# Attention scores by a transpose and two DMAs in place of a matmul and a wide copy

**Trace summary.** The page is one execution under the profiler, slowest core; times in us unless marked ns, Lnnn a source line. Parts: engine busy times, 40 slices in busy tenths (PEclk is TensorE's granted clock), DMA queues, the critical chain, the costliest instruction groups (busy, mean ns, idle before and its releaser), DMA issues.

```text
span 535.8 us, 21922 instructions
## 1 busy us (share of the span) xinstructions
PE 453.9 (85%) x9940; PEld 424.1 (79%) x9940; DVE 467.2 (87%) x876; ACT 366.3 (68%) x867; POOL 79.3 (15%) x56
## 2 busy tenths in 40 slices
PE   1669999999989986885787988989979799999995
PEld 0459888988889876774687988989869688988885
DVE  3798999999987789898779999999698989999982
ACT  1655999999994654456654565663667689888962
POOL 2101101111011234222221001111101202222000
PEclk9978999999999999899798998989998899999998
DMA  7500000000000000000000000000000000000000
GB/s 252 225 2 4 3 4 2 4 3 4 2 4 2 4 2 2 2 3 1 1 3 1 1 3 1 3 1 1 2 1 4 2 23 22 4 24 22 23 32 33
DMA packets 3708, 9.88 MB, mean 18 GB/s; under 512 B 1056, under 2 KB 1056, under 8 KB 3104
## 3 DMA queue, kind: packets, MB, share of 16 engines
q1 hardware_dynamic: 2560, 4.26, 2.2%
q10 hardware_dynamic: 1056, 4.23, 2.1%
HBM read 6.39 MB, written 2.10 MB: 16 GB/s over the span
## 4 chain that ended last, share of the span: by engine, by line
DVE 45%; ACT 22%; PE 22%; issue 4%; POOL 0%; ACTq 0%
ACT below L788 11%; PE acc L998 6%; PE acc L1001 6%; DVE rden L480 5%; DVE hits L397 4%; DVE hits L405 3%; PE pj L940 3%; PE acc L1006 3%; DVE cent L311 3%; DVE low L450 3%; DVE lnsum L303 3%; DVE rest L442 3%; DVE var L318 2%; DVE smb L339 2%; DVE att L492 2%
## 5 line engine op out<-in xcount | busy, mean ns | idle before, releaser
L998 PE MATMUL acc<-top,hits 128*128 128x65 bf16 x1024 | 193.0, 195 | 15.1 <-DVE hits L405 15.1
L998 PE MATMUL acc<-rest,hits 128*128 128x65 bf16 x1024 | 192.9, 196 | 0.0
L1001 PE MATMUL acc<-low,hits 128*128 128x65 bf16 x1024 | 192.8, 194 | 0.0
L1001 PE MATMUL acc<-rest,hits 128*128 128x65 bf16 x1024 | 192.7, 195 | 0.0
L1001 PE MATMUL acc<-top,hits 128*128 128x65 bf16 x1024 | 192.6, 194 | 0.0
L998 PE MATMUL acc<-low,hits 128*128 128x65 bf16 x1024 | 192.5, 194 | 0.0
L1006 PE MATMUL acc<-top,maskT 128*128 128x64 bf16 (+1 forms) x1024 | 143.5, 210 | 8.2 <-DVE low L450 8.2
L1006 PE MATMUL acc<-rest,maskT 128*128 128x64 bf16 (+1 forms) x1024 | 143.2, 210 | 0.0
L1006 PE MATMUL acc<-low,maskT 128*128 128x64 bf16 (+1 forms) x1024 | 143.2, 209 | 0.0
L788 ACT ACTIVATE below<-s1bc,hp 128x1024 int8<-128x1024 f32 x128 | 143.2, 1148 | 0.1
L998 PEld LDWEIGHTS acc<-top,hits 128*128 128x128 fp8e4 x1024 | 101.3, 99 | 27.2 <-DVE hits L405 17.0
(11 more groups left out here) (144 smaller groups left out, 961.3 us busy)
## 6 DMA issues: line engine op xcount, KB each, us to landing
hits<-in_adj ACTq DMA_DIRECT2D x4, 1024.0 KB, 8.7
out_x<-x SPq DMA_DIRECT2D x8, 256.0 KB, 2.1
x<-in_x SPq DMA_DIRECT2D x1, 1536.0 KB, 14.7
x<-in_x SPq DMA_DIRECT2D x2, 256.0 KB, 3.0
acol<-in_L_gnn_a ACTq DMA_DIRECT2D x4, 0.2 KB, 2.6
wnat<-in_L_gnn_W ACTq DMA_DIRECT2D x2, 16.0 KB, 2.8
wconv<-in_L_gnn_W_self SPq DMA_DIRECT2D x2, 16.0 KB
wconv<-in_L_gnn_W_neigh SPq DMA_DIRECT2D x2, 16.0 KB
```

The source lines that it names most:

```text
L998: mm(acc[:, c, o:o + V], C[:, par, j, rowt], cuts[s_][:, j, 0:V], start=(j == 0 and s_ == 0), stop=False)
L1001: last = mm(acc[:, c, o + V:o + VQ], miss[:, par, j, rowt], cuts[s_][:, j, V:VQ], start=False, stop=(j == T - 1 and s_ == 2))
```

**Timings so far.**

| what | before |
|---|---|
| median of three runs | 540.59 us |
| the profiled execution's own time | 537.88 us |
| its span | 535.8 us |
| VectorE busy | 467.2 us (87%) |
| TensorE matmul busy | 453.9 us (85%) |
| ScalarE busy | 366.3 us (68%) |
| GpSimd busy | 79.3 us (15%) |
| ScalarE sign pass, 128 x 1024 (L788) | 128 of 1148 ns |
| ScalarE square (L722) | 32 of 631 ns |
| ScalarE eviction of one row tile of two halves (L808, L809) | 128 pairs, 0.4 us from one pair's start to the next |
| chain that ended last | VectorE 45%, ScalarE 22%, TensorE 22% |

**Reference program.**

```python
def attention(h, adj, W, a):             # L0_gnn; L3_gnn is the same with relu at the end
    h = matmul(h, W)                     # (8, 1024, 64)
    s1, s2 = h @ a[:64, 0], h @ a[64:, 0]
    e = s1[:, :, None] + s2[:, None, :]
    e = where(e > 0, e, 0.2 * e)
    masked = where(adj[None] > 0, e, -9e15)
    return elu(matmul(softmax(masked, axis=-1), h))
...
for layer in (attention_elu, mean_neighbours, channel_softmax, attention_relu):
    x = x + layer(maximum(layernorm(x), 0.0))
```

**Modification.** The row of s1 is no longer made with matmuls. TensorE transposes column 0 of `hp` (the projected s1, 128 x 8) to 8 x 128 in a bank of its own, ScalarE copies that to `s1row`, and the sync queue writes it to a scratch tensor in DRAM and reads it back to all 128 partitions. `s1bc`, `s1row` and the DRAM scratch have two buffers. The order of each engine's step is changed as well: TensorE transposes and projects one row tile earlier, VectorE scales h and does the shift and mean before the first pair of bit operations, and ScalarE's evictions and sign passes are interleaved anew. The stores of the last layer go to the same queue as the two new DMAs of each item, three items behind them.

```diff
@@ -83,12 +83,10 @@
         wnat = [sb(f"wnat{g}", [D, D]) for g in range(2)]
         wtr = [sb(f"wtr{g}", [D, D]) for g in range(2)]
         acol = [sb(f"acol{g}", [D, 2]) for g in range(2)]
-        arep = [sb(f"arep{g}", [D, P]) for g in range(2)]
 
         wext = [sb(f"wext{g}", [P, 2 * G]) for g in range(2)]
         wconv = sb("wconv", [P, 4 * D])
         wstack = [sb(f"wstack{g}", [P, D]) for g in range(2)]
-        w1rep = [sb(f"w1rep{g}", [P, P]) for g in range(2)]
 
         lnsum = sb("lnsum", [P, T])
         cent = sb("cent", [P, T, D])
@@ -99,7 +97,9 @@
         h = sb("h", [P, 2, T, D])
         hT = sb("hT", [P, T // 2, P])
         hp = sb("hp", [P, 2, T, G + 2])
-        s1bc = sb("s1bc", [P, N])
+        s1row = sb("s1row", [T, 2, P])
+        s1bc = sb("s1bc", [P, 2, N])
+        s1_rows = nc.dram_tensor("s1_rows", [2, T, P], F32).ap()
         hc = sb("hc", [P, 2, T, 2 * D])
         ab = sb("ab", [P, T, D])
         soft = sb("soft", [P, 2, T, D])
@@ -148,7 +148,8 @@
         oc, osq = em1, en
 
         acc = ps("acc", [P, CH, 512])
-        tp = ps("tp", [P, 2, 512])
+        tp = ps("tp", [P, 512])
+        s1t = ps("s1t", [T, P])
         pj = ps("pj", [P, 2, 512])
         MEANS = P
         MAXIMA = P + D
@@ -157,9 +158,9 @@
         def mask_bank(t):
             return acc[:, t % CH].bitcast(BF16).rearrange("p (j i) -> p j i", i=P)
 
-        names = """x_in0 x_in1 x_in2 w_in row_in const_g ident_g identb_g rows_ps rows_sb wt_ps wt_sb arep_sb wa_ps wa_sb
+        names = """x_in0 x_in1 x_in2 w_in row_in const_g ident_g identb_g rows_ps rows_sb wt_ps wt_sb wa_ps wa_sb
             mask_nat mask_tr maskT_dve maskT_act acc_free deg_ps deg_sb deg1_sb base_sb base2_sb
-            ln_sum ln_cent ln_sq ln_ss ln_var ln_rstd h_done tr_done hT_done pj_done s1_done hp_done s1bc_done hc_done
+            ln_sum ln_cent ln_sq ln_ss ln_var ln_rstd h_done tr_done hT_done pj_done s1t_done s1row_done s1dram_done hp_done s1bc_done hc_done
             ab_done e1_done ln1_done feat_done sc_done smb_done shift_done
             smx_done mxt_done mcol_done diag_done mbc_done hm_done z08_done pre_done ex_done
             vq_done below_done c_done miss_done scm_done ee_done chE_done topcopy_done top_done rest_done low_done main_done
@@ -240,9 +241,27 @@
                 sync.dma_start(wconv[q, o + D:o + 2 * D], w_in["L1_gnn_W_neigh"]).then_inc(S["row_in"], 16)
             sync.dma_start(xs[:, 2:B], xv[:, 2:B]).then_inc(S["x_in2"], 16)
             ov = out.rearrange("b (p t) d -> p b (t d)", t=T)
-            for b in range(B):
+
+            def spread_s1(a):
+                n, par = att_item(*a), a[1] % 2
+                sync.wait_ge(S["s1row_done"], n)
+                sync.dma_start(s1_rows[par], s1row[:, par]).then_inc(S["s1dram_done"], 16)
+                sync.wait_ge(S["s1dram_done"], 16 * n)
+                flat = s1_rows[par].rearrange("(o t) p -> o (t p)", o=1)
+                sync.dma_start(s1bc[:, par], flat.to_broadcast([P, N])).then_inc(S["s1bc_done"], 16)
+
+            def store(b):
                 sync.wait_ge(S["x_done"], item(ATT3, b))
                 sync.dma_start(ov[:, b:b + 1], xs[:, b:b + 1]).then_inc(S["out_done"], 16)
+
+            for b in range(B):
+                spread_s1((ATT0, b))
+            for b in range(B):
+                if b >= 3:
+                    store(b - 3)
+                spread_s1((ATT3, b))
+            for b in range(B - 3, B):
+                store(b)
             sync.wait_ge(S["out_done"], 16 * B)
         W_IN, ROW_IN = 16 * 6, 16 * 12
 
@@ -552,20 +571,20 @@
                     max_B(b, other)
                     cent_A(a)
                     diff_F(f, other)
+                    var_A(a)
                     if not from_chan:
                         rden_F(f, other)
                     else:
                         fill(f, other)
-                    var_A(a)
                     diag_B(b)
                     if not from_chan:
                         att_F(f, other)
                         pos_F(f)
+                    h_A(a, half)
+                    shift_B(b, other)
+                    hm_B(b, f, other)
                     miss_B(b, other, 0)
                     cmp_B(b, other, 0)
-                    shift_B(b, other)
-                    hm_B(b, f, other)
-                    h_A(a, half)
                     top_B(b, other)
                     rest_B(b, other)
                     low_B(b, other)
@@ -631,9 +650,6 @@
 
 
             for g in range(2):
-                dve.wait_ge(S["w_in"], W_IN)
-                v.tensor_copy(arep[g][:], acol[g][:, 0:1].to_broadcast([D, P])).then_inc(S["arep_sb"], 1)
-            for g in range(2):
                 dve.wait_ge(S["wt_ps"], g + 1)
                 v.tensor_copy(wtr[g][:], acc[0:D, g, 0:D]).then_inc(S["wt_sb"], 1)
             dve.wait_ge(S["const_g"], 1)
@@ -645,7 +661,6 @@
                 for half in range(2):
                     q, o = slice(half * D, half * D + D), half * G
                     v.tensor_copy(wext[g][q, o:o + 2], acc[0:D, g, 128:130])
-                    v.tensor_copy(w1rep[g][q], acc[0:D, g, 256:256 + P])
                     v.tensor_copy(wstack[g][q], wnat[g][:] if g == 0 else wtr[g][:])
                     last = v.tensor_copy(wext[g][q, o + 2:o + G], wnat[g][:] if g == 0 else wtr[g][:])
                 last.then_inc(S["wa_sb"], 1)
@@ -724,7 +739,7 @@
             def hT_A(a, par):
                 if a and a[0] != CHAN:
                     act.wait_ge(S["tr_done"], tr_item(*a))
-                    s.activation(hT[:].rearrange("p k n -> p (k n)"), tp[:, 0], ACT.Copy,
+                    s.activation(hT[:].rearrange("p k n -> p (k n)"), tp[:], ACT.Copy,
                                  accum_out=hsum[:, par:par + 1]).then_inc(S["hT_done"], 1)
 
             def hp_A(a, par):
@@ -736,13 +751,10 @@
                              pj[:, :, 0:T // 2 * g].rearrange("p k (t g) -> p k t g", g=g), ACT.Copy)\
                     .then_inc(S["hc_done" if a[0] == MEAN else "hp_done"], 1)
 
-            def s1_A(a):
+            def s1_A(a, par):
                 if a and a[0] in ATT:
-                    if not very_first(a):
-                        act.wait_ge(S["below_done"], T * (att_item(*a) - 1))
-                    act.wait_ge(S["s1_done"], att_item(*a))
-                    s.activation(s1bc[:].rearrange("p (t k n) -> p k t n", k=2, n=P),
-                                 tp[:].rearrange("p k (t n) -> p k t n", n=P), ACT.Copy).then_inc(S["s1bc_done"], 1)
+                    act.wait_ge(S["s1t_done"], att_item(*a))
+                    s.activation(s1row[:, par], s1t[:], ACT.Copy).then_inc(S["s1row_done"], 1)
 
             def soft_A(a, par):
 
@@ -782,10 +794,10 @@
                 n = att_item(*b)
                 if j0 == 0:
                     act.wait_ge(S["hp_done"], n)
-                    act.wait_ge(S["s1bc_done"], n)
+                    act.wait_ge(S["s1bc_done"], 16 * n)
                     act.wait_ge(S["smx_done"], avg_item(*b))
                 for j in range(j0, j1):
-                    s.activation(below[:, j], s1bc[:], ACT.Sign, bias=hp[:, par, j, 1:2]).then_inc(S["below_done"], 1)
+                    s.activation(below[:, j], s1bc[:, par], ACT.Sign, bias=hp[:, par, j, 1:2]).then_inc(S["below_done"], 1)
 
             def ee_B(b, par):
                 if b and b[0] == CHAN:
@@ -843,11 +855,11 @@
                     soft_A(a, half)
                     ee_B(b, other)
                     softplus_A(a)
+                    hT_A(a, half)
                     evac_M(m, half, 1)
-                    hT_A(a, half)
+                    hp_A(a, half)
                     evac_M(m, half, 2)
-                    hp_A(a, half)
-                    s1_A(a)
+                    s1_A(a, half)
                     evac_M(m, half, 3)
                     return
                 if f and f[0] in ATT:
@@ -855,26 +867,28 @@
                 sq_A(a)
                 relu_F(f)
                 top_B(b, other)
+                evac_M(m, half, 0)
                 below_B(b, other, 0, 2)
-                evac_M(m, half, 0)
                 sq_F(f)
                 ee_B(b, other)
-                below_B(b, other, 2, 3)
                 elu_F(f)
                 ex_B(b, other)
-                below_B(b, other, 3, 4)
-                evac_M(m, half, 1)
+                below_B(b, other, 2, 3)
                 if m and m[0] == MEAN:
+                    evac_M(m, half, 1)
                     evac_M(m, half, 2)
                     evac_M(m, half, 3)
-                below_B(b, other, 4, 5)
                 hT_A(a, half)
+                if m and m[0] != MEAN:
+                    evac_M(m, half, 1)
+                below_B(b, other, 3, 5)
+                hp_A(a, half)
                 below_B(b, other, 5, 6)
                 if m and m[0] != MEAN:
                     evac_M(m, half, 2)
-                hp_A(a, half)
```

(57 more changed lines are left out.)

**Outcome.** Change in run time: +2.3%.

| what | before | after |
|---|---|---|
| median of all runs | 539.67 us | 552.0 us |
| ratio of the two, 95% interval | | 1.023 [1.0185, 1.0276] |
| the profiled execution's own time | 537.88 us | 553.85 us |
| its span | 535.8 us | 551.8 us |
| VectorE busy | 467.2 us | 466.2 us |

The kernel is 12.3 us slower by the medians, though ScalarE has 13.8 us less to do, TensorE's matmuls 6.0 us and VectorE 1.0 us. The profiled execution of the changed kernel is the slowest of its four and that of the kernel before the fastest, so the two spans differ by more than the medians: 16.0 us.

What follows compares the result with a forecast made beforehand. VectorE and ScalarE were taken to nearly fill each 16.66 us attention step. Sum: 540.6 - 3 - 1.5 + 5 + 1 + 0.5 = 542 us, in effect no change; range 534 to 553 us.

Steps and rivals of the forecast that it cites:

- The removed copy and matmuls are mostly off the path: Attention steps: the removed 1.02 us ScalarE copy stood in idle time; 3 us return, plus 1 to 2 us on TensorE.
- the 4.5 us of credit in the sum: Savings subtracted from 540.6 us: 3 us from VectorE's 6.9 us of Sign waits, 1.5 us on TensorE between layers.
- The two DMAs need 5.7 us: First layer: store and load in series take 5.7 us, ScalarE idles 2.4 us a step, steps reach 17.4 against 16.66.
- The 3.3 us set against them: ScalarE work left after the row copy to cover the DMAs: one Sign pass, two evictions and the square, 3.3 us.
- The 5 us forecast for the layer: First attention layer: 0.7 us more a step for some seven steps, 5 us.
- The last layer has no ELU and hides it: Last attention layer: 1.25 us less work without ELU, so the DMA latency is hidden there.
- Normalising first can wait for GpSimd where a layer begins: Layer starts: normalising before the first bit operations can wait for GpSimd, adding 0.5 us.
- The start costs 1 us: Kernel start: the spread of the scores begins behind the loads, adding 1 us.
- If the DMAs land within 5 us: Faster case, both attention layers: the two DMAs land within 5 us and the kernel takes 536 us.
- the strongest way to slower: Both attention layers: DMAs take 7 us, ScalarE idles 3.7 us a step, items stretch 1 to 2 us, 560 us.
- "slower": Whole kernel: outcome given chance 0.40, against 0.32 for faster and 0.28 for within 0.5%.

**Why the loss was larger than predicted, and partly for another reason.**

The main cause: the two DMAs take 4.7 us, between ScalarE's copy of the 8 rows and the next item's first sign pass, and both stand inside a loop of ScalarE and VectorE which already set the pace; the orders of work that hide those 4.7 us make the loop longer, from 16.66 to 17.15 us a step in the first layer and from 16.16 to 17.14 in the last. All orders put back and the DMAs not waited for, the kernel took 539.9 us (ratio to before 1.0008 [0.9984, 1.0033]). With the new orders and still no wait for the DMAs it took 549.5 us (1.0207 [1.0168, 1.0246]). The whole change took 552.0 us (1.023 [1.0185, 1.0276]). So about nine tenths of the 2.3% are the orders' cost, and up to a tenth (the intervals overlap) the remaining wait. With the old orders and the DMAs waited for the kernel took 564.9 us (1.0477 [1.0435, 1.0518]): the reordering saves about half of what the latency would have cost.

The traces show where the time goes. ScalarE squares once for every item of every layer; counted between these squares, the change adds 0.9 us up to the third, 4.2 us over the next seven (first layer, 1.6 of them waits for the DMAs), 2.4 us from there to the last layer's first, 4.9 us over its seven steps, and 3.6 us behind the last square: 16.0 us, where the medians have 12.3.

Point by point:

- *The removed copy and matmuls are mostly off the path; 3 us come back, and 1 to 2 us on TensorE where layers meet.* The first half held, more than said: with the old orders and no wait for the DMAs the time was unchanged within 0.3%, and from the third square to the last the trace gives back 0.3 us. ScalarE's copy of 1.02 us stood in the wait for VectorE's centring, which grew from 0.93 to 1.87 us. So the 4.5 us of credit in the sum are the first step that failed.
- *The two DMAs need 5.7 us, so ScalarE idles 2.4 us a step and the first layer's steps grow by 0.7 us.* This step had the cover wrong more than the DMAs. They took 4.7 us (1.2 for the row's write, 3.5 for the broadcast). The 3.3 us set against them counted ScalarE's work alone (a sign pass, two evictions, the square); its wait for VectorE's centring, 2.0 us, lies there too, and the cover was 5.4 us. In the steady step at 112 us the DMAs were done 0.7 us ahead of the first sign pass; only two steps of the first layer waited for them, 0.55 and 1.02 us. The steady step grew all the same, by 0.49 us: 0.16 through the row copy ahead of the last sign pass, 0.24 because the eviction put ahead of the sign passes starts only when TensorE has finished its row tiles, and 0.13 because the small Exp waits for VectorE. The 5 us forecast for the layer lie near the 4.2 of the trace, but for another reason: luck in part. I had treated the order of the pieces as free, and read only their sum.
- *The last layer has no ELU and hides it.* This is the step that failed most: its steps grew by 0.98 us (16.16 to 17.14), twice the first layer's. Without ELU, the small Exp comes up sooner and waits 1.31 instead of 0.44 us, because one sign pass fewer stands ahead of it.
- *Normalising first can wait for GpSimd where a layer begins, 0.5 us.* It waits in every step of the last layer, mostly 0.67 us, of a VectorE that fills its step, 5.6 us in all. VectorE's new order alone, with the DMAs not waited for, made the kernel 0.96% slower (544.96 us): the order is a term of 5 us, not of 0.5. How much of that is the wait for GpSimd was not isolated; the last layer's steady steps grew by 0.34 us.
- *The start costs 1 us.* It did: the third GpSimd power starts 0.95 us later (48.16 against 47.21).
- *If the DMAs land within 5 us, the time is 536.* They did, in 4.7 us in the steady steps, and the kernel took 552.0. Late DMAs were the strongest way to slower that the forecast named; it had no price for the orders that make them land in time.
- The sum said 542 us (its terms add up to 542.6), no change; 552.0 lies inside the range of 534 to 553, at its upper end, and "slower" was the likeliest of the three outcomes given. The central figure missed by 10 us, and that the range held it is luck: its upper part was meant for DMAs that come too late.

The engines' orders can't be charged one by one. VectorE's new order alone costs 0.96%; ScalarE's and TensorE's new order without VectorE's cost 6.07% (572.4 us); both together 2.07%. With ScalarE's sign passes late and VectorE's shift still behind the first bit operations, ScalarE waited 23.3 us for the small Exp's input; with the shift ahead of them it waited 6.5. So VectorE's new order is what makes ScalarE's bearable. An order that starts the spread sooner and leaves the rest of the loop alone was not tried.

At the end of the run 3.6 us more go (from ScalarE's last square to the end of the span, 46.5 us before and 50.1 after). With the same orders and no wait for the DMAs it was 48.7, so some 2.1 us belong to the orders. Here the first eviction ahead of the sign passes waits 2.79 us for TensorE:

```profile
519.63 0.32 ACT L820 ACTIVATE num<-acc,ex 128x65 f32<-128x65 f32 x1 [2.79 <-PE acc L1011]
```

and the last item's matmuls ran for about three microseconds at the lower of the clock's two levels (a granted clock of 0.50, or 1.2 GHz), where before they had 1.00, or 2.4 GHz, throughout. The windows of the changed kernel (busy us of each engine, granted clock behind them), then of the kernel before, then of the same orders with no wait for the DMAs:

```profile
518.00:532.00 14.00, 12.62 (x381) 12.29 (x377) 11.84 (x26) 11.91 (x25) 0.00 (x0) 1.00 0.12 43
532.00:536.00 4.00, 3.22 (x74) 3.22 (x74) 3.60 (x8) 0.47 (x3) 0.00 (x0) 0.73 0.01 4
534.00:535.00 1.00, 1.00 (x23) 1.00 (x21) 0.97 (x3) 0.00 (x0) 0.00 (x0) 0.50 0.00 0
```

```profile
504.00:518.00 14.00, 13.01 (x389) 12.69 (x389) 13.02 (x29) 12.36 (x28) 0.00 (x0) 1.00 0.07 22
518.00:522.00 4.00, 3.70 (x119) 3.70 (x120) 3.15 (x7) 0.93 (x4) 0.00 (x0) 1.00 0.02 4
```

```profile
513.00:530.00 17.00, 13.74 (x411) 13.42 (x412) 14.74 (x33) 12.28 (x27) 0.00 (x0) 1.00 0.15 49
530.00:534.00 4.00, 4.00 (x135) 4.00 (x132) 2.20 (x5) 0.93 (x4) 0.00 (x0) 1.00 0.19 66
```

By an estimate the lower clock cost 1.5 us in that execution: ScalarE's two next waits for TensorE were 3.99 and 2.86 us, against 3.31 and 2.06 in the run with the same orders. Why the clock fell is open. That TensorE had idled more ahead of it doesn't settle it: with no wait for the DMAs it was busy still less (13.74 of 17 us) and kept 1.00.

**What to carry to other kernels.**

Find the loop that sets the step, piece by piece in the timeline, and ask of each removed instruction whether it lies in it or in another's shadow; a shorter busy time in a shadow gives nothing. A latency that is to be hidden by reordering is paid for in that same loop: count each piece that changes its place, and each wait of another engine (here GpSimd's power) that the old order covered. Orders of coupled engines have to be judged together: ScalarE's and TensorE's new order without VectorE's cost three times what all of them together did (6.07% against 2.07%).

**What the runs showed of the hardware.**

- A 4 KB write from 8 partitions to DRAM let the next DMA go 1.2 to 1.6 us after its issue in twelve of sixteen cases (1.3 to 1.6 in the five with a 256 KB store issued 0.8 us ahead on the same queue), but 3.0 us in two (issued at 77.03 and 425.78 us) and 2.0 to 2.6 at the start. The one at 77.03 made the first sign pass wait 1.02 us. What sets this is open. The Trainium skill, "DMA: Bandwidth & Descriptors", section "Anatomy of one DMA — SWDGE (gpsimd) path", lays most of a DMA's fixed time of some 2 us on the confirmation of the last write, slowest to DRAM. It describes DMAs issued by GpSimd; these, issued by the sync queue, lie below that figure in twelve cases and above it in four.
- The broadcast of 4 KB to 128 partitions (512 KB written) landed 3.5 us after its issue (3.3 to 4.8). The same section's fit, also for DMAs issued by GpSimd, of 2.0 us plus the bytes at 436 GB/s would make it 3.2 us, an estimate from that page; the median in the trace lies a tenth above it.
- GpSimd's power over 128 x 8 took 2.80 us in the last layer while VectorE ran bit operations on two inputs, and 2.11 us with these moved away from it. It took 1.64 us in two places where such an operation began only 1.1 us into it (at 47.21 and 404.81 us before). The Trainium skill, "GPSIMD Engine Reference", section "1. Specifications", names VectorE instructions with two SBUF inputs as a cause of contention on the shared interface; that fits, though no run here isolates it.
